# Order of the first statistics, the mask and the high part of k, and no filler products in the first steps, in a cross-attention and FP4 feed-forward kernel

### What is the reference?

```python
# x (32,128,128), ctx (32,128,256), seq_len (32,1), b (128,), three weights of the FFN
def xattn(memory, query, b, seq_len):          # 16 heads of 8
    k_mem, v_mem = jnp.split(memory, 2, axis=2)
    logits = einsum('bhqd,bhkd->bhqk', heads(query) * 8 ** -0.5, heads(k_mem)) + b
    logits = logits + MASK_VALUE * (1.0 - valid)          # valid: key number < seq_len
    return merge(einsum('bhqk,bhkd->bhqd', softmax(logits), heads(v_mem)))

def ffn(x):                                    # fp4_linear rounds both operands to FP4, blocks of 16
    return fp4_linear(silu(fp4_linear(x, w_gate)) * fp4_linear(x, w_up), w_down)

x = x + xattn(ctx, layernorm(x), b, seq_len)
x = x + ffn(layernorm(x))
```

### Which lines change?

The row statistics of block 0 on VectorE (`bn_stats`, `bn_aggr`) come ahead of the eight operations that make the mask and bias, which are put into a function and called behind them. On ScalarE the high part of k is copied ahead of the bias columns, and for block 0 the wait for the mask stands between the two; the bias has a semaphore of its own, on which the transpose of k waits. The four groups of `keep_busy(10)` in steps -2 to 1 go; the 60 products before the steps stay.

```diff
--- before.py
+++ after.py
@@ -161,6 +161,7 @@
         k_low = sem("k_low")
         q_prep = [sem(f"q_prep_{stage}") for stage in ("h", "l")]
         k_high = sem("k_high")
+        k_bias = sem("k_bias")
         v_laid = sem("v_laid")
         k_turned = sem("k_turned")
         q_turned = sem("q_turned")
@@ -406,12 +407,13 @@
                         if n == 0:
                             act.wait_ge(pool_const, CONSTANTS)
                             act.wait_ge(vec_const, VEC_CONSTANTS)
-                            act.wait_ge(mask_vec, 8)
                         if n in FIRST_OF:
                             act.wait_ge(kv_loaded[FIRST_OF[n]], 16)
-                    copy(k_split[:, o, :, 3, 0:2], bm_parts[:, n, :].bitcast(F32).unsqueeze(1).broadcast_to((P, H, 2)))
                     copy(k_split[:, o, :, 0:3:2, :], kv_all[:, n, 0:U].rearrange("p (h d) -> p h d", d=DH)
                          .unsqueeze(2).broadcast_to((P, H, 2, DH))).then_inc(k_high, 1)
+                    if n == 0:
+                        act.wait_ge(mask_vec, 8)
+                    copy(k_split[:, o, :, 3, 0:2], bm_parts[:, n, :].bitcast(F32).unsqueeze(1).broadcast_to((P, H, 2))).then_inc(k_bias, 1)
                 n, o = t - 2, p
                 if here(n):
 
@@ -480,22 +482,24 @@
                 nc.vector.memset(v_places(o)[:, :, 1, :, 16 + DH], 1.0).then_inc(vec_const, 1)
 
 
-            dve.wait_ge(mask_loaded, 32)
-            dve.wait_ge(pool_const, 4)
-            nc.vector.tensor_copy(lens_f[:, :], lens[:, :]).then_inc(mask_vec, 1)
...
-            nc.vector.tensor_tensor(bm_parts[:, :, 1], bm[:, :], bm_parts[:, :, 0].bitcast(F32), ALU.subtract).then_inc(mask_vec, 1)
+            def masks():
+
+                dve.wait_ge(mask_loaded, 32)
+                dve.wait_ge(pool_const, 4)
+                nc.vector.tensor_copy(lens_f[:, :], lens[:, :]).then_inc(mask_vec, 1)
...
+                nc.vector.tensor_tensor(bm_parts[:, :, 1], bm[:, :], bm_parts[:, :, 0].bitcast(F32), ALU.subtract).then_inc(mask_vec, 1)
 
             def grid_step(k, src, scale, inv, scaled, magnitude, shifted, grid, signal, count, scale_free, magnitudes):
 
@@ -575,6 +579,8 @@
                         dve.wait_ge(pool_const, CONSTANTS)
                     wait(dve, ln1_vec[LN_STATS], n + 1)
                     nc.vector.bn_aggr(ln_mv[:, LN1, :], ln1_stats[:, :]).then_inc(ln1_vec[LN_AGGR], 1)
+                if n == 0:
+                    masks()
                 n, o = t, p
                 n, o = t - 2, p
                 if here(n):
@@ -769,16 +775,12 @@
 
                     wait(pe, max_vec[MAX0], n + 1)
                     products(s_ps, q_rows[:, o], k_rows[:, o], 1, ROWS_SCORES, scores_done)
-                if t < 2:
-                    keep_busy(10)
                 n, o = t + 2, p
                 if here(n):
 
                     wait(pe, q_prep[Q_L], n + 1)
                     bank_emptied(t, (qm_kept, t + 1), (k_kept, t + 2), (q_kept, t + 2))
                     turn(q_split[:, o], q_turned)
-                if t < 2:
-                    keep_busy(10)
                 n, o = t, p
                 if here(n):
 
@@ -793,10 +795,9 @@
                 if here(n):
 
                     wait(pe, k_low, n + 1)
+                    wait(pe, k_bias, n + 1)
                     bank_emptied(t, (q_kept, t + 3), (qm_kept, t + 1), (k_kept, t + 2))
                     turn(k_split[:, o], k_turned)
-                if t < 2:
-                    keep_busy(10)
                 n, o = t - 5, 1 - p
                 if here(n):
 
```

More of the change, by code:

```diff
@@ L497, in _ @@
-            dve.wait_ge(mask_vec, 7)
-            nc.vector.tensor_tensor(bm_parts[:, :, 1], bm[:, :], bm_parts[:, :, 0].bitcast(F32), ALU.subtract).then_inc(mask_vec, 1)
+            def masks():
+                dve.wait_ge(mask_loaded, 32)
+                dve.wait_ge(pool_const, 4)
+                nc.vector.tensor_copy(lens_f[:, :], lens[:, :]).then_inc(mask_vec, 1)
+                dve.wait_ge(mask_vec, 1)
+                nc.vector.tensor_scalar(nonempty[:, :], lens_f[:, :], 0.0, 1.0, ALU.max, ALU.min).then_inc(mask_vec, 1)
+                dve.wait_ge(mask_vec, 2)
+                nc.vector.tensor_scalar(q_scale[:, :], nonempty[:, :], float(DH) ** -0.5, None, ALU.mult).then_inc(mask_vec, 1)
+                nc.vector.tensor_copy(key_no_f[:, :], key_no[:, :]).then_inc(mask_vec, 1)
+                dve.wait_ge(mask_vec, 4)
+                nc.vector.tensor_scalar(masked[:, :], lens_f[:, :], key_no_f[:, 0:1], MASK_VALUE, ALU.is_le, ALU.mult).then_inc(mask_vec, 1)
+                dve.wait_ge(mask_vec, 5)
+                nc.vector.scalar_tensor_tensor(bm[:, :], nonempty[:, :], bias_col[:, 0:1], masked[:, :], ALU.mult, ALU.add).then_inc(mask_vec, 1)
+                dve.wait_ge(mask_vec, 6)
+                nc.vector.tensor_copy(bm_parts[:, :, 0], bm[:, :]).then_inc(mask_vec, 1)
+                dve.wait_ge(mask_vec, 7)
+                nc.vector.tensor_tensor(bm_parts[:, :, 1], bm[:, :], bm_parts[:, :, 0].bitcast(F32), ALU.subtract).then_inc(mask_vec, 1)
```

### What does the profiler show before the change?

The page is one execution under the profiler, slowest core; times in us unless marked ns, Lnnn a source line. Parts: engine busy times, 40 slices in busy tenths (PEclk is TensorE's granted clock), DMA queues, the critical chain, the costliest instruction groups (busy, mean ns, idle before and its releaser), DMA issues. The chain is left out here.

```text
span 303.4 us, 8502 instructions
## 1 busy us (share of the span) xinstructions
PE 276.7 (91%) x3181; PEld 222.4 (73%) x3181; DVE 256.5 (85%) x670; ACT 202.9 (67%) x426; POOL 174.9 (58%) x323
## 2 busy tenths in 40 slices
PE   5588797999999999999999999999999999995663
PEld 5587686677888888888888888888888888863442
DVE  4266736899999999999999999999999999988651
ACT  2235337688777777777777777778887777772220
POOL 3622415666666666666666666666666666456331
PEclk9979669799999999999999999999999999999775
DMA  5993000000000000000000000000000000000000
GB/s 133 319 336 119 2 2 3 0 2 2 1 19 2 21 0 22 2 19 0 19 3 17 2 21 2 19 2 19 2 17 3 19 2 17 4 19 2 17 17 17
DMA packets 11576, 9.48 MB, mean 31 GB/s; under 512 B 720, under 2 KB 10768, under 8 KB 11536
## 3 DMA queue, kind: packets, MB, share of 16 engines
q1 hardware_dynamic: 11536, 8.95, 9.9%
HBM read 6.85 MB, written 2.10 MB: 29 GB/s over the span
## 5 line engine op out<-in xcount | busy, mean ns | idle before, releaser
L321 POOL TENSOR_TENSOR g_scaled<-g_in,g_inv 128x480 f32<-128x480 f32 x34 | 34.2, 1006 | 43.7 <-DVE g_inv L513 43.7
L694 PE MATMUL s_ps<-k_rows,q_rows 26*128 26x128 f32 x512 | 42.9, 286 | 4.9 <-DVE neg_max L646 4.9
L646 DVE TENSOR_REDUCE neg_max<-s_ps 128x8 f32<-128x1024 f32 x32 | 38.7, 1210 | 8.0 <-PE s_ps L694 8.0
L694 PEld LDWEIGHTS s_ps<-k_rows,q_rows 26*128 26x128 f32 x512 | 33.8, 188 | 15.6 <-issue 9.1
L685 PE MATMUL rows_ps<-ident_f,q_split 128*128 128x128 f32 x256 | 41.6, 286 | 3.4 <-POOL q_split L366 2.2
L694 PE MATMUL st_ps<-qm_rows,k_rows 28*128 28x128 f32 x512 | 42.6, 285 | 0.2 <-ACT probs L431 0.2
L694 PEld LDWEIGHTS st_ps<-qm_rows,k_rows 28*128 28x128 f32 x512 | 33.7, 187 | 11.6 <-issue 11.1
L685 PEld LDWEIGHTS rows_ps<-ident_f,q_split 128*128 128x128 f32 x256 | 30.1, 145 | 14.0 <-issue 5.9
L549 DVE TENSOR_REDUCE neg_max<-s_ps 128x8 f32<-128x1024 f32 x32 | 39.1, 1223 | 0.7 <-PE s_ps L694 0.7
L357 POOL TENSOR_TENSOR gq<-g_grid,g_scale 128x480 f32<-128x480 bf16 x34 | 34.1, 1004 | 8.7 <-DVE g_grid L521 8.0
L379 ACT ACTIVATE q_rows<-rows_ps 128x512 fp32r<-128x512 f32 x32 | 19.1, 598 | 28.7 <-PE rows_ps L685 28.7
(11 more groups left out here) (88 smaller groups left out, 567.9 us busy)
## 6 DMA issues: line engine op xcount, KB each, us to landing
kv_all<-in_ctx_dram SPq DMA_DIRECT2D x1, 3072.0 KB, 19.9
out_dram<-x_all SPq DMA_DIRECT2D x16, 128.0 KB, 1.8
kv_all<-in_ctx_dram SPq DMA_DIRECT2D x1, 768.0 KB, 7.4
x_all<-in_x_dram SPq DMA_DIRECT2D x1, 384.0 KB, 4.4
kv_all<-in_ctx_dram SPq DMA_DIRECT2D x1, 256.0 KB, 3.6
w_raw<-in_L_ffn_w_down_dram SPq DMA_DIRECT2D x1, 176.0 KB, 3.7
x_all<-in_x_dram SPq DMA_DIRECT2D x1, 128.0 KB, 2.2
w_raw<-in_L_ffn_w_gate_dram SPq DMA_DIRECT2D x1, 128.0 KB, 3.3
```

The source lines that it names most:

```text
L321: nc.gpsimd.tensor_tensor(blocks(g_scaled[:, :]), blocks(g_in[:, :]), each_block(g_inv[:, :]), ALU.mult).then_inc(grid_vec[G_SCALED], 1)
L646: nc.vector.tensor_reduce(neg_max[:, 0:HC], scores, AX_X, ALU.max, negate=True).then_inc(max_vec[MAX0], 1)
L694: last = nc.tensor.matmul(dst[:, e, i, :], rows_l[at, i, :], rows_r[at, i, :], start=True, stop=True)
```

### How fast was the old version?

| what | value |
|---|---|
| median of 2 runs | 305.89 us |
| profiled execution, its own time | 305.35 us |
| span of that execution | 303.4 us |
| PE busy | 276.7 us (91%) |
| DVE busy | 256.5 us (85%) |
| ACT busy | 202.9 us (67%) |
| POOL busy | 174.9 us (58%) |
| context of blocks 0 and 1 (256 KB), issue to landing | 3.6 us |

### Did it help?

New time over old: 1.0227, so slower.

The kernel takes 309.63 us after the change (median of 11 runs, 309.23 to 315.4), against 305.75 us for the kernel before, run beside it (median of 10). The ratio is 1.0227, with a 95% interval of 1.017 to 1.0285; it leaves out executions over 1.5% longer than the fastest of their kernel, so it is larger than the ratio of the medians, 1.0127. The change makes the kernel slower, where 301.4 us had been forecast: by 3.9 us or 1.3% by the medians, by 2.3% by that ratio, and whether by more than 2% the interval leaves open.

What follows compares the result with a forecast made beforehand. The first 43 us were taken to be bound by one block's operations waiting across engines, with TensorE almost always busy behind; 1.1 + 6.4 = 7.5 us gained, less 3.0 for the clock, gave 4.5, so 301.4 us (297.8 to 304.3).

Steps and rivals of the forecast that it cites:

- The start, 1.1 us.: Before the first transposes: k's high part copied without waiting for the mask, GpSimd's low part starting earlier; gain 1.1 us.
- The filler's cost on the path, 6.4 us.: Steps -2 to 1 on TensorE: exposed time of the removed groups of ten filler products; gain 6.4 us.
- So what the start gains should reach the end undiminished: Behind the first 43 us: TensorE almost always busy, so time gained earlier is kept to the end.
- The clock, 3 us: the step that failed.: TensorE at the lower clock through step 0 and longer, six to ten product groups slower: 2.5 to 4 us lost, 3 taken.
- the strongest way to the other side: Lower clock from step -1 to about 60 us: some 20 groups cost 0.45 us more each, eating all gain; 307.5 us.

### Why was the prediction wrong?

The main cause of the slowdown, shown: without the filler products TensorE's granted clock fell to its lower level at about 14 us and stayed there until 65 us, 51.5 us instead of 17.2 in the first 66. It was so in all its runs: the mean clock over the span was 0.874 to 0.899, against 0.917 to 0.976 in runs of the kernel before. With the filler back and the new order kept, the clock was low for 17 us as before and the kernel took 304.47 us, not to be told from before (305.2); with the filler removed from the old order alone it took 313.32. With filler placed where TensorE waits anyhow, up to step 3, the clock stayed high in the profiled execution and the kernel took 297.87 us. From there to the changed kernel's 309.63 us it is 11.8 us, taken from separate comparisons, in which the kernel before took 306.39 and 305.75 us. What makes the clock fall or rise at one moment and not at another is not shown.

Point by point:

- *The start, 1.1 us.* The prediction said that k's high part, freed of the mask, would be copied as soon as the context is there, and that GpSimd would start 1.1 us earlier. The mechanism held. In the profiled execution the context took 4.0 us instead of 3.6, and the start moved by 0.7 us; with the filler put back in the new order the context took 3.6 us again, and the first transposes began at 9.62 instead of 10.67 us, 1.05 us earlier.
- *The filler's cost on the path, 6.4 us.* The prediction counted as exposed 0.4 us in step -2, 1.8 in step -1, 1.0 in step 0 and 3.2 in step 1. From the second half of block 2's scores to block 3's first scores, the part of step 1 that holds its filler, where the kernels before and after both ran at the lower clock, the removal gave 3.2 us (9.22 to 6.00). Step -2 gave about 0.35 us (1.05 at block 0's scores, less 0.7 of the start). In steps -1 and 0 the lower clock hid it: 0.3 us was gained in the one and 1.1 lost in the other, so no run shows the 1.8 and 1.0 us by themselves.
- *"So what the start gains should reach the end undiminished", since TensorE is almost always busy behind it.* True only at an unchanged clock. With filler in the waits up to step 3 and the clock held, a lead of 8.6 us at block 3's first scores was still 8.3 us at the end of the span. In the changed kernel a lead of 3.2 us turned into 4.8 us behind: steps 2 and 3 (block 3's first scores to block 5's), which have no filler in either kernel, took 8.0 us longer.
- *The clock, 3 us: the step that failed.* The prediction let the low level last "through step 0 and longer" and charged six to ten groups of products, 2.5 to 4 us, of which it took 3. The low level lasted through step 3, to 65 us. Steps 2 and 3 alone hold 14 groups of four or eight products that took 1.06 to 1.12 us each; 12 of them took 0.63 to 0.66 us in the kernel before. These two steps cost the 8.0 us, more than the whole gain of 7.5 us that was forecast, and against the kernel whose clock was held the low level cost 11.8 us. The prediction had named a low level until about 60 us as the strongest way to the other side, with 20 groups and 307.5 us; that is what came about, and the time was another 2 us longer. But its range ended at 304.3 us, below that case. The profile of before spoke against leaving it out: even with 160 filler products its clock was low three times, from about 16.2 to 19.6, 33.3 to 43.5 and 57.2 to 60.6 us, the last of these in a step that never had filler. So the charge for a lower clock had to run over all steps up to the dense ones, not over those from which the filler was taken.

The Trainium skill ("TensorE: Matmul & The Clock Gate", section "What's actually happening") states that "the default state is throttled, and activity releases the throttle". This case agrees in so far as every profile of a kernel with filler in steps -2 to 1, or in some of them, shows less of the first 66 us at the low level than the two without (0 to 37 us against 51.5 and 55). Still, in the changed kernel TensorE was busy for 39.41 of the 43 us from 22 to 65 us and the throttle was not released. The same page of the Trainium skill, section "HAM oscillation — how this bites in real kernels", charges half of the time spent at the low level; for 51.5 us that would be an estimate of 26 us. The 11.8 us measured here are less than half of it. Part of the difference is that TensorE waits more at the higher clock: from the second half of block 0's scores to block 5's first scores it stood in waits for about 6.5 of 51.15 us in the changed kernel, and with the clock held for about 3.9 of 37.28 us, with 8.8 us of filler ahead of waits besides.

### What carries over to other kernels?

Products that nobody reads may be what keeps the clock of TensorE up; before taking them out, read the granted clock over the stretches behind them and not only the time that they fill. What they cost and what they do can be had apart: put ahead of waits in which TensorE is idle anyhow, and continued until the pipeline was dense, they held the clock in the profiled execution at little cost on the path, and five of six executions took under 299 us (median 297.87, against 309.63 without them and about 305 with them behind the products). Continued only to step 1 they did not do so reliably: four executions took from 295.8 to 310.89 us. When a change moves the time and the program behind it is the same, compare the starts of the same operation step by step: here it showed a gain of 3.2 us turning into a loss of 4.8 in two steps from which nothing had been taken.

### What did the runs show of the hardware?

- The lower clock outlasted its occasion by far. In the changed kernel it fell in a wait of 1.32 us and stayed for 51 us, in stretches in which the rows show TensorE 81 to 94% busy (16.12 of 20.00 us, 8.77 of 9.50, 20.19 of 21.50); ahead of its rise TensorE was 100% busy from 55 to 65 us, at 0.50 all that time.
- An idle stretch of the same kind need not bring it down: with filler in steps -2 and -1 the same wait of 1.32 us passed at full clock, and the clock fell only at 24.5 us, in a wait of 0.73 us. In the kernel before, a wait of 2.16 us ahead of the first transposes passed at full clock too (0.66 us for four); without filler in the old order one of 2.08 us at the same place did not (1.11 us).
- Executions of one and the same kernel differ by the clock: with filler in the waits up to step 1 they took 295.8 us at a mean clock of 0.972, 299.78 at 0.954, 305.32 at 0.932 and 310.89 at 0.905.
